# Token shift by DMA inside the attention, and layer norm statistics in two halves

## The chip, the cores and the metric

The kernel runs on one core of a Trainium2 chip. The metric is the device time of one execution in microseconds. The core has TensorE (matmuls and transposes), VectorE, ScalarE and GpSimd, a queue of its own for each of them, and SyncE (SP), whose queue here does nothing but wait for semaphores and issue DMA copies. The page abbreviates them PE (PEld is its weight load), DVE, ACT, POOL and SP.

## The reference, cut to what matters

The whole model is a chain: a layer norm and two windowed transformer layers, a sliding attention, again a layer norm and two windowed layers, then a mixture of experts, a linear attention and a second mixture. Only the windowed layer is touched by the change. There are 4 sequences of 1024 tokens with 128 channels, and a windowed layer is

```
def shift_token(t):
    t1, t2 = jnp.split(t, 2, axis=-1)
    t2 = jnp.pad(t2, ((0, 0), (1, 0), (0, 0)))[:, :-1]
    return jnp.concatenate([t1, t2], axis=-1)

h = shift_token(x)                    # first shift, ahead of the attention
...                                   # q, k, v, rotary, attention over windows of 64
x = x + o @ wo
h = shift_token(x)                    # second shift, ahead of the feed forward
mu = h.mean(-1, keepdims=True)
var = h.var(-1, keepdims=True)
h = (h - mu) / jnp.sqrt(var + 1e-05) * lg + lb
h = h @ w1 + b1
a, g = jnp.split(h, 2, axis=-1)
h = a * jax.nn.gelu(g, approximate=False)
x = x + h @ w2 + b2
```

So the second shift leaves channels 0 to 63 of a token where they are and takes channels 64 to 127 from the token before, zero at the head of a sequence. The statistics and the norm of a token are over its own first half and its neighbour's second half.

## The kernel before, in words

The 4096 tokens lie in 32 tiles (`NT`) of 128 tokens, one token to a partition, eight tiles (`TPB`) to a sequence. `Z` holds the activations, `H` the shifted and later normed ones, `X` the residual stream of the whole model. `windowed` runs `layernorm` and then, for each of two layers, `windowed_prep`, `windowed_attention`, `arrive`, `shift_tokens` and `feed_forward`. It is called twice, so there are four windowed layers in an execution. Every such part is one or more `nc.Block()`: each engine gets its own list of instructions, and a block ends when all its engines have come to their end. Within a block the order on each engine is written out by hand, and semaphores are the only link between engines; `after(eng, name, u)` makes an engine wait until step `name` of tile `u` is done.

`windowed_attention` is a pipeline over tiles, in turns. In turn i TensorE projects tile i+2 and i+3, takes scores of tile i (`scores`), multiplies with the values of tile i-1 (`values`) and projects their output (`y_mm`); VectorE ends the turn with `residual(i-1)`, which adds the output to `Z` and signals `res`. ScalarE's `v_copy(i+1)` writes the values of a tile to `V` (L457), and signals `v`. SP's loop (L645 to L651) copies for each tile u the neighbouring half windows of `V` into `VA`, by two DMAs that signal `va`; `values(u)` waits for them. `V` and `VA` have four slots (`VRING`).

`arrive` is a block in which SP waits for all loads. `shift_tokens` (L959 to L983) builds the shifted tile array: per sequence, TensorE multiplies the second halves of eight tiles by the shift matrix `shm` and adds the product with `cam`, which carries the last token of a tile into the first row of the next; ScalarE copies the four results from PSUM to `H`; VectorE copies the unmoved halves of all tiles from `Z` to `H`.

`feed_forward` is a pipeline over 16 units of two tiles. VectorE takes `bn_stats` of tiles (`stats`, L1083), turns the results of eight tiles into mean and variance (`moments`, L1086 to L1097), GpSimd computes `rstd` (L1015, L1017), and VectorE norms a unit in place (`norm`, L1102). TensorE transposes the unit (`turned`, L1026), ScalarE copies the transposed unit, TensorE multiplies up (`up`, L1035), ScalarE takes gelu, VectorE the product (`product`, L1112), TensorE multiplies down (`down`, L1045), and VectorE adds (`residual`). In step i TensorE does `turned(i)`, `up(i-1)`, `down(i-2)`; `down(i-1)` waits for `product(i-1)` and `residual(i-2)`. VectorE's steps 0 and 1 of every four also take the statistics of four tiles each, and step 1 then does `moments` for the next eight. In the last layer of a pair (`ends`) VectorE also has `half(i)`, which adds half of `Z` to `X`. Ahead of the loop come the statistics of tiles 0 to 7, `moments(0)`, `norm(0)` and `norm(1)`.

Of the kernel before, what the change touches and what calls it, by code (L numbers as in the profile page):

```python
# [12 lines left out]
ALU = mybir.AluOpType  # L13
# [8 lines left out]
P = 128  # L22
# [27 lines left out]
def bass_macaron(nc, x_in, wqkv, qsc, ksc, wo, lng, lnb, w1, b1, w2, awqkv, awout,  # L50
# [4 lines left out]
    with ctx:  # L55
# [161 lines left out]
        def fb(name, shape, dt=F32):  # L217
# [25 lines left out]
        W2 = fb("W2", [P, HC, C])  # L243
        lg = fb("lg", [P, 1])
        lb = fb("lb", [P, 1])
        shm = fb("shm", [P, P])
        cam = fb("cam", [P, P])
        qkrow = fb("qkrow", [P, 2, HD])
        hB = fb("hB", [P, 2, SEQ + 1])
        kRs = fb("kRs", [P, 2, 4, BQ + KRING * P])  # L250
# [11 lines left out]
            "v", "oT", "q_cos", "q_sin", "q_ss", "k_ss", "q_ssm", "k_ssm", "k_norm", "max0", "max1", "rec", "osb", "res",  # L262
            "q_sum", "q_done", "k_rot", "k_done", "va", "vw0", "vw1")}
        n_w = {k: 0 for k in W}
        with nc.Block() as block:
            @block.vector
            def _(dve):

                dve.memset(V[:], 1.0)
                dve.memset(VA[:], 1.0)  # L270
                dve.memset(hT[:], 0.0)
                dve.memset(hB[:], 0.0)
                dve.memset(kRs[:], 0.0)

        def windowed_attention():
# [8 lines left out]

            def landed(u):
                return 32 * (base["va"] + u + 1)

            def after(eng, name, u):

# [6 lines left out]
            with nc.Block() as block:  # L296
# [216 lines left out]
                def _(dve):  # L513
# [58 lines left out]
                    def residual(u):  # L572
                        after(dve, "y_mm", u)
                        nc.vector.tensor_tensor(Z[:, u, :], Z[:, u, :], psO[:, 260:260 + C], ALU.add).then_inc(W["res"], 1)

                    for i in turns:
                        if inside(i + 2):
                            rotary(i + 2, 1, t2, "q_sin", "q_sum")
                        if inside(i):
                            kT_copy(i)  # L580
                        if inside(i + 2):
                            sums(i + 2, 1, "k")
                        if inside(i - 1):
                            reciprocals(i - 1)
                        if inside(i + 2):
                            floor(i + 2, 1, "k")
                        if inside(i - 1):
                            normalise(i - 1)
                        if inside(i + 3):
                            h_copy(i + 3)  # L590
                        if inside(i):
                            neg_max(i, 0)
                            neg_max(i, 1)
                        if inside(i + 2):
                            after(dve, "q_sq", i + 2)
                            rotary(i + 2, 0, t1, "q_cos", "q_done")
                            sums(i + 2, 0, "q")
                            k_norm(i + 2)
                            floor(i + 2, 0, "q")
                        if inside(i - 1):  # L600
                            residual(i - 1)
# [40 lines left out]

                @block.sync
                def _(sp):
                    for u in range(NT):  # L645
                        after(sp, "v", u)
                        if base["va"] + u > 0:
                            sp.wait_ge(W["va"], landed(u - 1))
                        after(sp, "values", u - VRING)
                        sp.dma_start(VA[0:BQ, u % VRING], V[P - BQ:P, (u - 1) % VRING]).then_inc(W["va"], 16)  # L650
                        sp.dma_start(VA[BQ:P, u % VRING], V[0:P - BQ, u % VRING]).then_inc(W["va"], 16)  # L651

        def sliding_attention():

# [36 lines left out]
            with nc.Block() as block:  # L691
# [235 lines left out]
                def _(sp):  # L927
                    for u in range(units):
# [3 lines left out]
                        if u >= 2:  # L932
# [12 lines left out]
        uT = fb("uT", [P, 2, HC, 2 * P])  # L945
        yT = fb("yT", [P, 2, 2 * P])
        mhalf = fb("mhalf", [P, 1])
        sh_done = sem("sh_done")
        n_sh = [0]
        F = {k: sem("f_" + k) for k in ("stats", "spread", "halves", "var", "eps", "rstd", "norm", "t", "yT", "up", "gelu", "u", "down",  # L950
                                        "half", "res")}
        n_f = [0]
        with nc.Block() as block:
            @block.vector
            def _(dve):
                dve.memset(uT[:], 1.0)
                dve.memset(mhalf[:], -0.5)

        def shift_tokens():  # L959

            banks = [psF[:, 0, :], psF[:, 1, :], psF[:, 2, :], psO[:, :]]
            s0 = n_sh[0]
            with nc.Block() as block:
                @block.tensor
                def _(pe):
                    for b in range(BATCH):
                        t = TPB * b

                        nc.tensor.matmul(banks[b][:, :], shm[:], Z[:, t:t + TPB, 64:128], start=True, stop=False)
                        nc.tensor.matmul(banks[b][:, 64:512], cam[:], Z[:, t:t + TPB - 1, 64:128],  # L970
                                         start=False, stop=True).then_inc(sh_done, 1)

                @block.scalar
                def _(act):
                    for b in range(BATCH):
                        act.wait_ge(sh_done, s0 + b + 1)
                        nc.scalar.copy(H[:, TPB * b:TPB * b + TPB, 64:128],
                                       banks[b].rearrange("p (t c) -> p t c", c=64))

                @block.vector  # L980
                def _(dve):
                    nc.vector.tensor_copy(H[:, :, 0:64], Z[:, :, 0:64])
            n_sh[0] += BATCH  # L983

        def feed_forward(ahead, ends):

# [18 lines left out]
            with nc.Block() as block:  # L1005
# [73 lines left out]
                @block.vector  # L1079
                def _(dve):  # L1080
                    def stats(t0, n):
                        for t in range(t0, t0 + n):
                            done = nc.vector.bn_stats(st[:, t, :], H[:, t, :])  # L1083
                        done.then_inc(F["stats"], 1)

                    def moments(g, parts):  # L1086
                        ts = slice(8 * g, 8 * g + 8)
                        dve.wait_ge(F["stats"], parts)
                        nc.vector.tensor_tensor(mean[:, ts], st[:, ts, 1], st[:, ts, 4], ALU.add)
                        nc.vector.tensor_tensor(tmpb[:, ts], st[:, ts, 1], st[:, ts, 4], ALU.subtract)  # L1090
                        nc.vector.tensor_tensor(var[:, ts], st[:, ts, 2], st[:, ts, 5], ALU.add).then_inc(F["spread"], 1)
                        dve.wait_ge(F["spread"], gbase + g + 1)
                        nc.vector.tensor_scalar(mean[:, ts], mean[:, ts], 0.5, None, ALU.mult)
                        nc.vector.tensor_tensor(tmpb[:, ts], tmpb[:, ts], tmpb[:, ts], ALU.mult)
                        nc.vector.tensor_scalar(var[:, ts], var[:, ts], 1.0 / C, None, ALU.mult).then_inc(F["halves"], 1)
                        dve.wait_ge(F["halves"], gbase + g + 1)
                        nc.vector.scalar_tensor_tensor(var[:, ts], tmpb[:, ts], 0.25, var[:, ts], ALU.mult, ALU.add).then_inc(F["var"], 1)  # L1097

                    def norm(i):
                        dve.wait_ge(F["rstd"], gbase + i // 4 + 1)  # L1100
                        for t in (2 * i, 2 * i + 1):
                            last = nc.vector.tensor_scalar(H[:, t, :], H[:, t, :], mean[:, t:t + 1], rstd[:, t:t + 1],  # L1102
                                                           ALU.subtract, ALU.mult)
                        last.then_inc(F["norm"], 1)

# [58 lines left out]
        def windowed_prep(l):  # L1164

            arrive()
            with nc.Block() as block:
                @block.sync
                def _(sp):
                    fetch(sp, [(W2[:], w2[l].rearrange("(a p) n -> p a n", p=P)), (shm[:], shift), (cam[:], carry)])  # L1170

                @block.vector
                def _(dve):
                    nc.vector.tensor_scalar(W1g[:], W1[:], lg[:], None, ALU.mult)
                    tables = comb[:].rearrange("p t x a d -> p (t x) (a d)")
                    nc.vector.tensor_tensor(tables, tables, qkrow[:].rearrange("p a d -> p (a d)").unsqueeze(1)
                                            .to_broadcast([P, 2 * TPB, 2 * HD]), ALU.mult)
                    dve.wait_ge(prep_mm, n_pmm[0] + 1)
                    nc.vector.tensor_tensor(b1f[:], b1c[:], psO[:, 0:2 * HC], ALU.add)

                @block.tensor
                def _(pe):
                    for c in range(2 * HC):
                        last = nc.tensor.matmul(psO[:, c:c + 1], W1[:, c, :], lb[:], start=True, stop=True)
                    last.then_inc(prep_mm, 1)
            n_pmm[0] += 1
# [5 lines left out]
        def windowed(after):  # L1192

            layernorm(X, Z, ahead=windowed_loads(0))
            for l in range(DEPTH):
                windowed_prep(l)
                windowed_attention()
                arrive()
                shift_tokens()
                feed_forward(windowed_loads(l + 1) if l + 1 < DEPTH else after, l + 1 == DEPTH)  # L1200

        def sliding():
# [930 lines left out]
```

## Time and profile before

| | |
|---|---|
| median of 3 runs | 2793.79 us (2791.28 to 2797.43) |
| profiled execution, its own time | 2789.08 us |
| its span, first to last instruction | 2787.3 us |
| mean granted clock of TensorE | 0.912 |
| TensorE busy | 2293.2 us (82%) |
| VectorE busy | 1887.3 us (68%) |
| ScalarE busy | 1465.3 us (53%) |
| GpSimd busy | 1193.3 us (43%) |
| the four windowed attentions start at | 48.2, 430.0, 1327.0 and 1705.0 us |

Times in the profile are microseconds from the span's start. A busy share is an average over stages with different limits. A row of the timeline gives the start, the length from the first to the last of a run of like instructions, engine, line and operation, and in brackets how long the engine had been idle before and what released it. The granted clock is 1.00 at TensorE's full rate (2.4 GHz) and 0.50 at half of it (1.2 GHz).

### The profile page before, as it was taken

The page shows a single profiled execution, that of the slowest core. Times are in us where ns is not written, and L with a number is a line of the kernel's source. Part 1 is how long each engine was busy: PE and PEld are TensorE (multiplying, and loading weights), DVE is VectorE, ACT ScalarE, POOL GpSimd, SP SyncE. Part 2 cuts the span into 40 slices and gives each one's busy share as a digit, 9 for nine tenths or more (in the row PEclk, how much of TensorE's full clock was granted, in tenths as well). Part 3 has the DMA queues.
Part 4 walks back from the last instruction along what each step waited for, and adds up shares of the span by engine and source line. Part 5 has one row for each costly group of instructions (what it writes and reads, how often), then busy time and mean ns, then how long its engine had stood idle before and what let it go on. Part 6 is the DMA issues. An engine that isn't in the chain of part 4 may idle for free. (4 is left out here: it accounts for less than half of the span.)

```text
span 2787.3 us, 77103 instructions
## 1 busy us (share of the span) xinstructions
PE 2293.2 (82%) x28724; PEld 1666.6 (60%) x28724; DVE 1887.3 (68%) x4634; ACT 1465.3 (53%) x4092; POOL 1193.3 (43%) x1220
## 2 busy tenths in 40 slices
PE   2999998999869999996899988999874472996175
PEld 1777685777656777775577766777673251655143
DVE  5777556788555555555778756878566862996882
ACT  2888635888336666665688834888532012332011
POOL 1777415777103333331677713777300182110056
PEclk9999999999989999998999999999995585997577
DMA  2111111111102222222111110111013032002012
GB/s 80 35 33 33 25 39 29 33 33 35 52 6 61 59 57 60 56 58 72 33 33 36 33 39 21 33 33 33 17 34 86 10 42 40 2 2 61 0 28 33
DMA packets 100123, 104.71 MB, mean 38 GB/s; under 512 B 19632, under 2 KB 78000, under 8 KB 98992
## 3 DMA queue, kind: packets, MB, share of 16 engines
q1 hardware_dynamic: 88496, 91.43, 12.7%
q0 software_dynamic: 11264, 8.40, 2.3%
q8 instruction: 234, 3.83, 0.6%
q14 instruction: 129, 1.06, 0.1%
HBM read 27.54 MB, written 12.58 MB: 14 GB/s over the span
## 5 line engine op out<-in xcount | busy, mean ns | idle before, releaser
L606 POOL TENSOR_TENSOR t<-t 128x256 f32<-128x256 f32 x256 | 180.6, 727 | 440.3 <-DVE t L517 440.3
L620 POOL TENSOR_TENSOR t<-qn,comb 128x512 f32<-128x512 f32 x256 | 321.8, 1279 | 0.0
L922 POOL TENSOR_TENSOR qk<-t 128x512 f32<-128x512 f32 x128 | 161.8, 1285 | 355.5 <-issue 294.9
L474 ACT ACTIVATE prob<-psS,negmax 128x128 f32<-128x128 f32 x1024 | 279.3, 392 | 0.1
L526 DVE COPY kRs<-psS 128x512 f32<-128x512 f32 x128 | 88.5, 692 | 212.9 <-PE psS L332 212.9
L873 DVE TENSOR_TENSOR t<-psF,comb 128x1024 f32<-128x1024 f32 x128 | 155.7, 1218 | 99.2 <-PE psF L703 95.0
L1793 POOL DMA_INDIRECT xg<-yd,idx x64 | 62.9, 983 | 331.7 <-DVE idx L1929 314.0
L517 DVE TENSOR_TENSOR t<-psF,comb 128x512 f32<-128x512 f32 x256 | 173.7, 679 | 19.7 <-PE psF L309 13.8
L606 POOL TENSOR_TENSOR qk<-t 128x256 f32<-128x256 f32 x256 | 183.3, 740 | 0.0
L481 ACT COPY probT<-psPO 128x512 f32<-128x512 f32 x256 | 148.9, 583 | 62.1 <-PE psPO L361 61.0
L534 DVE TENSOR_REDUCE ss<-sq 128x8 f32<-128x512 f32 x256 | 172.6, 674 | 9.8 <-ACT sq L434 9.8
L397 PEld LDWEIGHTS psPO<-WO,oT 128*128 128x128 f32 x1024 | 124.7, 192 | 85.6 <-ACT oT L468 85.6
L434 ACT ACTIVATE sq<-psF 128x512 f32<-128x512 f32 x256 | 154.2, 606 | 27.7 <-PE psF L314 23.6
L562 DVE TENSOR_REDUCE negmax<-psS 128x4 f32<-128x512 f32 x256 | 164.4, 683 | 3.6 <-PE psS L351 2.6
L397 PE MATMUL psPO<-WO,oT 128*128 128x128 f32 x1024 | 146.6, 286 | 8.1 <-ACT oT L468 8.1
L309 PE MATMUL psF<-WA,hB 128*128 128x512 f32 x256 | 139.2, 627 | 16.8 <-DVE t L517 12.1
L382 PE MATMUL psPO<-VA,probT 128*64 128x65 f32 x2048 | 146.3, 225 | 5.7 <-issue 5.7
L382 PE MATMUL psPO<-V,probT 128*64 128x65 f32 x2048 | 146.7, 225 | 0.0
L382 PEld LDWEIGHTS psPO<-VA,probT 128*64 128x64 f32 x2048 | 128.9, 137 | 27.7 <-issue 24.0
L318 PE MATMUL psF<-WA,hB 128*128 128x512 f32 x256 | 134.2, 606 | 6.2 <-ACT V L457 6.2
L314 PE MATMUL psF<-WA,hB 128*128 128x512 f32 x256 | 135.7, 612 | 0.0
L628 POOL TENSOR_TENSOR qk<-t,rn 128x512 f32<-128x512 f32 x128 | 134.2, 1048 | 0.0
(307 smaller groups left out, 6210.8 us busy)
## 6 DMA issues: line engine op xcount, KB each, us to landing
VA<-V SPq DMA_DIRECT2D x256, 130.0 KB, 2.4
VW<-V SPq DMA_DIRECT2D x256, 65.0 KB, 2.2
VW<-V SPq DMA_DIRECT2D x256, 32.5 KB, 1.9
comb<-in_rope_a SPq DMA_DIRECT2D x4, 1024.0 KB, 6.5
yd<-Z SPq DMA_DIRECT2D x2, 2048.0 KB, 9.2
WA<-in_wqkv SPq DMA_DIRECT2D x4, 768.0 KB, 4.2
E<-in_ew SPq DMA_DIRECT2D x2, 1024.0 KB, 7.2
acc<-X SPq DMA_DIRECT2D x1, 2048.0 KB, 15.6
```

Of the source, the lines that this page charges most:

```text
L382: last = nc.tensor.matmul(psPO[r:r + BQ, 1 + q, s * (HD + 1):(s + 1) * (HD + 1)], probT[:, q, s, r:r + BQ], v[:, u % VRING, 2 * s + q, :], ...
L397: last = nc.tensor.matmul(psO[:, 260:260 + C], oT[:, c, :], WO[:, c, :], start=(c == 0), stop=(c == 3))
L434: nc.scalar.activation(sq[:, a * GW:(a + 1) * GW], psF[:, a, :], ACT.Square).then_inc(W[x + "_sq"], 1)
L474: last = nc.scalar.activation(prob[:, q, s, :], psS[:, q, s * P:(s + 1) * P], ACT.Exp, bias=negmax[:, q, s:s + 1])
L481: nc.scalar.copy(probT[:, q].rearrange("p s n -> p (s n)"), psP[:, q, :]).then_inc(W[f"pT{q}"], 1)
L517: nc.vector.tensor_tensor(out[:, 0], psF[:, 0, :].rearrange("p (h d) -> p h d", d=HD), comb[:, u % TPB, x, 0].unsqueeze(1).to_broadcast([P ...
L534: nc.vector.tensor_reduce(ss[:, a * HG:(a + 1) * HG], sq[:, a * GW:(a + 1) * GW] .rearrange("p (h d) -> p h d", d=HD), AX.X, ALU.add).then ...
L562: nc.vector.tensor_reduce(negmax[:, q, :], psS[:, q, :].rearrange("p (s n) -> p s n", n=P), AX.X, ALU.max, negate=True).then_inc(W[f"max{q ...
L606: return nc.gpsimd.tensor_tensor(out[:, a, :, 32 * h:32 * h + 32], x[:, a, :, 32 * h:32 * h + 32], y[:, a, :, 32 - 32 * h:64 - 32 * h], AL ...
L620: last = nc.gpsimd.tensor_tensor(out[:, 1], qn[:, 1], comb[:, u % TPB, x, 1].unsqueeze(1) .to_broadcast([P, HG, HD]), ALU.mult)
L873: nc.vector.tensor_tensor(out[:], psF[:, 0:2, :].rearrange("p a (h d) -> p a h d", d=HD), comb[:, u // 2 % TPB, x].unsqueeze(2).to_broadca ...
L922: last = nc.gpsimd.tensor_tensor(qk2[:, u % 2, :, :, 32 * h:32 * h + 32], t1[:, :, :, 32 * h:32 * h + 32], t2[:, :, :, 32 - 32 * h:64 - 32 ...
```

## The change

`shift_tokens` goes, and with it the matrices `shm` and `cam` and their loads. The second shift is done by DMA from `Z` to `H`, on SP's queue within the attention: after the `VA` copies of tile u, SP does `shift(u - 4)`, and at the end the last four tiles. `shift(t)` waits for the residual add of tile t and for the landing of the copies of tile t-1, then issues a copy of 127 rows of 64 channels (`H[1:P]` from `Z[0:P-1]`) and, but for the head of a sequence, one of a single row from the tile before. VectorE clears the rows at the heads of sequences at the start of the attention. The unmoved half is no longer copied: statistics and norm read it from `Z`. So each tile has two `bn_stats` of 64 channels and two norms of 64 channels, and `moments` combines four partial means and variances where it had two.

```
+        moved = sem("moved")
+            m0 = n_moved[0]
+            n_moved[0] += 16 * (2 * NT - BATCH)
+            def moved_by(t):
+                return m0 + 16 * (2 * t - (t + TPB - 1) // TPB)
...
+                    nc.vector.memset(H[0:1, :, 64:128].rearrange("p (b t) c -> p b t c", t=TPB)[:, :, 0, :], 0.0)
                     for i in turns:
...
+                    def shift(t):
+                        after(sp, "res", t)
+                        if moved_by(t) > 0:
+                            sp.wait_ge(moved, moved_by(t))
+                        sp.dma_start(H[1:P, t, 64:128], Z[0:P - 1, t, 64:128]).then_inc(moved, 16)
+                        if t % TPB:
+                            sp.dma_start(H[0:1, t, 64:128], Z[P - 1:P, t - 1, 64:128]).then_inc(moved, 16)
+
                     for u in range(NT):
                         after(sp, "v", u)
...
                         sp.dma_start(VA[BQ:P, u % VRING], V[0:P - BQ, u % VRING]).then_inc(W["va"], 16)
+                        if u >= 4:
+                            shift(u - 4)
+                    for t in range(NT - 4, NT):
+                        shift(t)
...
-        def shift_tokens():
...
                     def stats(t0, n):
+                        dve.wait_ge(moved, n_moved[0] - 16 * (2 * (NT - t0 - n) - (NT - t0 - n) // TPB))
                         for t in range(t0, t0 + n):
-                            done = nc.vector.bn_stats(st[:, t, :], H[:, t, :])
+                            nc.vector.bn_stats(st4[:, t, 0, :], Z[:, t, 0:64])
+                            done = nc.vector.bn_stats(st4[:, t, 1, :], H[:, t, 64:128])
...
                     def moments(g, parts):
-                        nc.vector.tensor_tensor(mean[:, ts], st[:, ts, 1], st[:, ts, 4], ALU.add)
-                        nc.vector.tensor_tensor(tmpb[:, ts], st[:, ts, 1], st[:, ts, 4], ALU.subtract)
-                        nc.vector.tensor_tensor(var[:, ts], st[:, ts, 2], st[:, ts, 5], ALU.add).then_inc(F["spread"], 1)
+                        parts4 = st4[:, ts].rearrange("p t a (k c) -> p t (a k) c", c=3)
+                        nc.vector.tensor_reduce(mean[:, ts], parts4[:, :, :, 1], AX.X, ALU.add)
+                        nc.vector.tensor_reduce(var[:, ts], parts4[:, :, :, 2], AX.X, ALU.add).then_inc(F["spread"], 1)
                         dve.wait_ge(F["spread"], gbase + g + 1)
-                        nc.vector.tensor_scalar(mean[:, ts], mean[:, ts], 0.5, None, ALU.mult)
-                        nc.vector.tensor_tensor(tmpb[:, ts], tmpb[:, ts], tmpb[:, ts], ALU.mult)
-                        nc.vector.tensor_scalar(var[:, ts], var[:, ts], 1.0 / C, None, ALU.mult).then_inc(F["halves"], 1)
+                        nc.vector.tensor_scalar(mean[:, ts], mean[:, ts], 0.25, None, ALU.mult).then_inc(F["halves"], 1)
+                        nc.vector.tensor_scalar(var[:, ts], var[:, ts], 1.0 / C, None, ALU.mult)
                         dve.wait_ge(F["halves"], gbase + g + 1)
+                        nc.vector.tensor_tensor(dev[:, ts], parts4[:, :, :, 1], mean[:, ts].unsqueeze(2).to_broadcast([P, 8, 4]),
+                                                ALU.subtract).then_inc(F["dev"], 1)
+                        dve.wait_ge(F["dev"], gbase + g + 1)
+                        nc.vector.tensor_tensor(dev[:, ts], dev[:, ts], dev[:, ts], ALU.mult).then_inc(F["square"], 1)
+                        dve.wait_ge(F["square"], gbase + g + 1)
+                        nc.vector.tensor_reduce(tmpb[:, ts], dev[:, ts], AX.X, ALU.add).then_inc(F["sum"], 1)
+                        dve.wait_ge(F["sum"], gbase + g + 1)
                         nc.vector.scalar_tensor_tensor(var[:, ts], tmpb[:, ts], 0.25, var[:, ts], ALU.mult, ALU.add).then_inc(F["var"], 1)
...
                         for t in (2 * i, 2 * i + 1):
-                            last = nc.vector.tensor_scalar(H[:, t, :], H[:, t, :], mean[:, t:t + 1], rstd[:, t:t + 1],
+                            nc.vector.tensor_scalar(H[:, t, 0:64], Z[:, t, 0:64], mean[:, t:t + 1], rstd[:, t:t + 1],
+                                                    ALU.subtract, ALU.mult)
+                            last = nc.vector.tensor_scalar(H[:, t, 64:128], H[:, t, 64:128], mean[:, t:t + 1], rstd[:, t:t + 1],
                                                            ALU.subtract, ALU.mult)
...
-                    fetch(sp, [(W2[:], w2[l].rearrange("(a p) n -> p a n", p=P)), (shm[:], shift), (cam[:], carry)])
+                    fetch(sp, [(W2[:], w2[l].rearrange("(a p) n -> p a n", p=P))] )
...
                 arrive()
-                shift_tokens()
                 feed_forward(windowed_loads(l + 1) if l + 1 < DEPTH else after, l + 1 == DEPTH)
```

## Rows read from the trace of the kernel before

**Rows 1.** Windows: stretch, its length, busy per engine (instructions), granted clock, DMA.
```profile
480.00:488.33 8.33, 8.33 (x106) 6.15 (x105) 6.55 (x15) 6.96 (x20) 6.22 (x8) 1.00 0.14 32
...
732.47:738.00 5.53, 4.98 (x15) 3.88 (x16) 3.91 (x21) 2.03 (x3) 1.38 (x2) 0.55 0.81 297
...
742.00:796.00 54.00, 54.00 (x341) 49.97 (x341) 35.77 (x119) 20.53 (x53) 3.79 (x4) 1.00 0.00 1
```

**Rows 2.** Timeline of VectorE at the hand-over of the first, second and fourth layer.
```profile
338.11 0.29 DVE L574 TENSOR_TENSOR Z<-Z,psPO 128x128 f32<-128x128 f32 x1 [3.74 <-PE psPO L397]
...
349.60 1.64 DVE L1083 BATCH_NORM_STATS2 st<-H 128x6 f32<-128x128 f32 x8 [9.26 <-PEq L963]
...
718.53 0.29 DVE L574 TENSOR_TENSOR Z<-Z,psPO 128x128 f32<-128x128 f32 x1 [2.58 <-PE psPO L397]
719.53 1.23 DVE L982 COPY H<-Z 128x2048 f32<-128x2048 f32 x1 [0.72 <-PEq L119]
727.13 1.65 DVE L1083 BATCH_NORM_STATS2 st<-H 128x6 f32<-128x128 f32 x8 [6.37 <-PEq L963]
...
1992.01 0.29 DVE L574 TENSOR_TENSOR Z<-Z,psPO 128x128 f32<-128x128 f32 x1 [2.58 <-PE psPO L397]
...
2000.60 1.65 DVE L1083 BATCH_NORM_STATS2 st<-H 128x6 f32<-128x128 f32 x8 [6.37 <-PEq L963]
```

**Rows 3.** Timeline of the second layer's feed forward up to TensorE's first transpose.
```profile
728.81 0.17 DVE L1089 TENSOR_TENSOR mean<-st 128x8 f32<-128x8 f32 x1
728.90 0.17 DVE L1090 TENSOR_TENSOR tmpb<-st 128x8 f32<-128x8 f32 x1
...
729.53 0.17 DVE L1097 SCALAR_TENSOR_TENSOR var<-tmpb,var 128x8 f32<-128x8 f32 x1
...
731.81 1.11 DVE L1102 TENSOR_SCALAR H<-H,mean,rstd 128x128 f32<-128x128 f32 x4 [2.11 <-POOL rstd L1017]
732.47 0.69 PE L1026 MATMUL psPO<-idt,H 128*128 128x128 f32 x2 [6.25 <-DVE H L1102]
```

**Rows 4.** Timeline of an attention turn, VectorE and SP; last, line L651 over the execution (duration ns min/median/max).
```profile
487.79 0.27 DVE L574 TENSOR_TENSOR Z<-Z,psPO 128x128 f32<-128x128 f32 x1
...
492.00 0.46 SPq L650 DMA_DIRECT2D VA<-V  x1
492.50 0.60 SPq L651 DMA_DIRECT2D VA<-V  x1
...
L651 SPq DMA_DIRECT2D VA<-V x128: 584/597/2024, 60.5 to 1974.5; - x128
```

**Rows 5.** Timeline of the second layer's preparation and the attention's first transpose.
```profile
426.84 0.62 DVE L1174 TENSOR_SCALAR W1g<-W,lg 128x768 f32<-128x768 f32 x1 [0.70 <-PEq L119]
427.37 2.28 DVE L1176 TENSOR_TENSOR comb<-comb,qkrow 128x2048 f32<-128x2048 f32 x1
427.75 0.42 SPq L108 DMA_DIRECT2D cam<-in_carry  x1
429.57 0.15 DVE L1179 TENSOR_TENSOR b1f<-b1c,psPO 128x6 f32<-128x6 f32 x1
...
430.03 0.30 PE L301 MATMUL psPO<-idt,Z 128*128 128x128 f32 x1 [1.73 <-PEq L1167]
```

**Rows 6.** DMA view: issues, KB each, us from issue to landing; a queue's packets, MB, share.
```profile
trilm<-in_tril SPq DMA_DIRECT2D x1, 64.0 KB, 1.9
...
yd<-Z SPq DMA_DIRECT2D x2, 2048.0 KB, 9.2
...
q0 software_dynamic: 11264, 8.40, 2.3%
```

**Rows 7.** Timeline of a feed forward turn with moments, second layer, VectorE and TensorE.
```profile
755.13 1.26 DVE L1112 SCALAR_TENSOR_TENSOR uT<-psF,b1f,gl 128x256 f32<-128x256 f32 x3
...
756.32 0.41 DVE L1126 SCALAR_TENSOR_TENSOR X<-psPO,X 128x256 f32<-128x256 f32 x1
756.65 0.59 DVE L1102 TENSOR_SCALAR H<-H,mean,rstd 128x128 f32<-128x128 f32 x2
...
757.84 1.50 PE L1045 MATMUL psPO<-W,uT 128*128 128x128 f32 x12
```

More of the change, by code:

```diff
@@ L245, in bass_macaron @@
         lb = fb("lb", [P, 1])
-        shm = fb("shm", [P, P])
-        cam = fb("cam", [P, P])
         qkrow = fb("qkrow", [P, 2, HD])
@@ L264, in bass_macaron @@
         n_w = {k: 0 for k in W}
+        moved = sem("moved")
+        n_moved = [0]
         with nc.Block() as block:
@@ L947, in bass_macaron @@
         mhalf = fb("mhalf", [P, 1])
-        sh_done = sem("sh_done")
-        n_sh = [0]
-        F = {k: sem("f_" + k) for k in ("stats", "spread", "halves", "var", "eps", "rstd", "norm", "t", "yT", "up", "gelu", "u", "down",
+        st4 = fb("st4", [P, NT, 2, 6])
+        dev = fb("dev", [P, NT, 4])
+        F = {k: sem("f_" + k) for k in ("dev", "square", "sum", "stats", "spread", "halves", "var", "eps", "rstd", "norm", "t", "yT", "up", "gelu", "u", "down",
                                         "half", "res")}
@@ L957, in _ @@
                 dve.memset(mhalf[:], -0.5)
-        def shift_tokens():
[L961 to L983, printed above, removed]
         def feed_forward(ahead, ends):
```

## The prediction, made before the changed kernel was run

> **What bounds the kernel now.** I read the page's busy shares, then the stretches around the four places where the shift runs, since an average over stages decides nothing. In the windowed attention a turn of one tile takes 8.33 us and TensorE is busy for all of it; in the steady feed forward it is again busy for the whole window, at granted clock 1.00 [rows 1]. Both loops are TensorE's: other engines' work there is free until it makes TensorE wait. Between them stands a hand-over without loop work. In the second of the four layers the last residual add of the attention ends at 718.82, and the first `bn_stats` of the feed forward starts at 727.13: 8.31 us, in which TensorE does the shift's matmuls and nothing else. In the first layer it is 338.40 to 349.60, 11.20 us, in the fourth 1992.30 to 2000.60, 8.30 us, in the third as in the fourth [rows 2]. In sum 36.1 us. Then TensorE still waits for statistics, moments, GpSimd's `rstd` and the first norm, until 732.47 [rows 3].
>
> **Removed: the block of `shift_tokens`.** VectorE's copy of the unmoved half (1.23 us) lies beside the matmuls; these and ScalarE's last copy set the length. What stays of a hand-over is the ends of two blocks (the attention's and the small one of `arrive`): from 718.82 to the copy's start at 719.53, 0.71 us [rows 2].
>
> SP is new there. The attention's block cannot end before SP has issued the copies of tile 31, and they wait for its residual add. Two issues in a row took 0.46 and 0.60 us, 0.50 us apart [rows 4]: 1.10 us, plus some 0.05 for the semaphore. Nothing waits for their landing: `stats(0, 4)` asks for tiles 0 to 3 only. New hand-over 0.71 + 1.15 = 1.86, and 36.1 - 4 x 1.86 = **28.7 us saved**. Bounds: with 0.42 us an issue, as a load took [rows 5], 1.6 each, 29.7 saved; with both issues at the 2.02 us of the slowest second VA issue [rows 4], 4.8 each, 16.9 saved. I take the median issues, because SP has nothing else under way then.
>
> The loads of `shm` and `cam`, two issues a layer, go too; SP issues them under VectorE's 2.28 us product of the tables [rows 5]: nothing. The `memset` (one partition, 256 elements, by the element rate below under 0.3 us) stands at the attention's start, where VectorE waits for TensorE's first transpose: nothing; uncovered, 1 us in four layers.
>
> **Moved: the shift into the attention, on SP's queue.** Per layer 32 copies of 127 rows of 256 bytes and 28 of one row. Queued behind them on SP are the next tile's VA copies, and `values` on TensorE waits for those. SP issues VA at 492.00 and is free 1.1 us later for the rest of the turn [rows 4]; another pair fits. After VA(u) comes shift(u-4). The residual add at 487.79 is that of tile u-3, a turn newer than needed [rows 4], so this wait is open when SP reaches it. The other, for the landing of shift(u-5), is open if a copy lands within a turn of 8.33 us. VA(u) is read by `values(u)` two turns after its issue, which covers a small delay.
>
> How long does a copy take? A 64 KB load of 128 rows landed after 1.9 us [rows 6]; a copy shared by 16 DMA engines is about that. If 127 rows can't be shared, one engine moves them all. The price of a row: 2 MB in 512-byte rows is 256 on each of 16 engines, and `yd` landed after 9.2 us, so (9.2 - 1.9) / 248 = 29 ns [rows 6]. 1.9 + 127 x 0.029 = 5.6 us, below 8.33. Bound from below: 1.9 us. From above: GpSimd's gathers and scatters, 2.3% of 16 x 2787.3 us over 11264 packets, 91 ns each [rows 6]: 1.9 + 11.6 = 13.5 us, and SP would pace the attention. It decides at (8.33 - 1.9) / 127 = 51 ns a row. I take 29 ns: plain copies on the same queue, of rows half as long. So: nothing.
>
> The Trainium skill, "DMA: Bandwidth & Descriptors", section "Why a DMA increments its semaphore by 16 and not by 1", speaks against this edit: a copy is spread over the largest count up to 16 that divides its slowest dimension, and 127 partitions go to one engine. No row of before has such a copy. Shared, a landing would be 1.9 us, by the page's rule 5.6; the sum is the same by both.
>
> **Added: half-width statistics and norm.** Prices are start to start.
> - `bn_stats`, 128 wide: 1.65 / 8 = 0.20 us [rows 2]. VectorE's element rate from two shapes: 8 wide 0.09 us apart [rows 3], 256 wide 0.33 [rows 7], 1.0 ns an element. 64 wide: 0.20 - 0.06 = 0.14. A tile costs 0.28 for 0.20: +0.08.
> - `tensor_scalar` with column operands, 128 wide: (1.11 - 0.59) / 2 = 0.26 [rows 3, 7]; 768 wide, 0.53 [rows 5]; slope 0.42 ns. 64 wide: 0.23. A tile costs 0.46 for 0.26: +0.20.
> - `moments`: from 728.81 to 729.70, 0.89 us, seven instructions in three dependent steps [rows 3]. New: nine in six steps. A dependent step costs its duration and some 0.03 us; 8 elements take 0.17, 32 by the element rate 0.19 to 0.21. 0.11 + 0.22 + 0.20 + 0.24 + 0.22 + 0.22 + 0.17 = 1.4: +0.5.
>
> On the path ahead of the first transpose lie eight tiles of statistics (+0.64), one `moments` (+0.5) and the first pair's norm (+0.4): 1.54 us, times four **6.2 us lost**. The second pair's norm is covered by the first transpose and ScalarE's copy of it.
>
> In the steady loop only the turns with `moments` are tight. In the last layer of a pair VectorE goes into `product` at 755.13 with no idle time, the residual behind it ends at 756.73, and TensorE's `down` starts at 757.84: 1.1 us of slack, 1.0 after the semaphore [rows 7]. New work in such a turn: norm +0.4, statistics +0.32, moments +0.5 = 1.2. TensorE waits 0.2 us, in two turns (a third lies in the start, where TensorE is behind anyway) of two layers: **0.8 us lost**. The other layers lack the 0.33 us `half` of that turn: nothing. Bounds: with no gain from half width (norm +0.26, statistics +0.20 a tile) the start costs 0.52 + 1.6 + 0.5 = 2.6 us and the turns wait 0.8 in four and 0.4 in four more: 10.5 + 4.8 = 15 us. If halves cost half, only `moments` is left: 2 us. I take the slopes, since they come from the same kinds of instruction.
>
> **The sum.** 28.7 - 6.2 - 0.8 = 21.7 us off. The profiled execution took 2789.08 us (span 2787.3), so 2767.4 for its like; the median of the runs is 4.7 us higher, 2793.8, so **2772 us**.
>
> TensorE's clock is left out of the sum. It stands at 0.55 in the 5.5 us after the restart at 732.47 [rows 1]; TensorE had then been idle for 6.25 us [rows 3]. After the change it idles some 9 us and will restart at the low level as well. A low stretch longer or shorter by 1 us is 0.5 us of work, so +-2 us in four layers.
>
> **Rivals.**
> 1. *SP's queue paces the attention (slower).* Place: the wait for `moved` ahead of each shift, with the VA copies behind it. For it: that the bulk price holds for a lone DMA engine is shown by no row. Against: 29 ns is far from 51. At 66 ns a landing takes 10.3 us, 2.0 over the turn; 12 us of slack go first, then 30 x 2.0 - 12 = 48 us a layer, 190 in all: about 2960 us. If the copies are shared out after all, it is dead.
> 2. *The block's end waits for the last copies to land (no change).* A hand-over is then 0.05 + 0.5 + 5.6 + 0.7 = 6.9 us, and 20 us of the gain go: 2792 us. Against: TensorE's next block began at 430.03, 0.3 us after VectorE's last instructions and hardly later than a load issued at 427.75 can land [rows 5].
> 3. *Halves cost like wholes.* 28.7 - 15 = 13.7 off: 2780 us. For it: an instruction's fixed part is most of a narrow one. Against: the slopes.
>
> **How the numbers follow.** Forecast 0.74, rival 3 0.14, rival 1 0.07, rival 2 0.05. The range reaches from the cheapest hand-over with cheap halves (29.7 - 2 = 27.7 off, 2766, less 2 us of clock) to rival 3 and 2 us of clock: 2764 to 2782. It leaves out rivals 1 and 2. This kernel can be told from no change by about 0.2%, 5.6 us: the forecast and rival 3 are faster (0.88), rival 2 the same (0.05), rival 1 slower (0.07).
>
> **What the profile after would show.** The four gaps from the last residual add to the first `bn_stats` near 1.9 us, with two SP issues in each. The residual adds of the attention still 8.33 us apart; the long H copy landing after 5.6 us if one engine carries it, after 2 if 16 do. `bn_stats` 0.14 us apart, norms 0.23, `moments` 1.4 us. TensorE idle about 9 us ahead of its first transpose, and up to 0.2 us ahead of some `down`. Wrong would be turns over 8.4 us (rival 1), gaps of 6 us and more (rival 2), or an SP issue of the long copy that takes microseconds.

## The result, and the profile after

The changed kernel takes 2768.7 us, median of 6 runs (2766.47 to 2770.68), beside 2791.2 for 6 runs of the kernel before (2787.95 to 2797.43). The ratio is 0.9916, with a 95% interval of 0.9903 to 0.9929: 0.84% faster, which is well beyond the 0.2% that can be told from no change. The forecast was 2772.0 with 2764 to 2782. The profiled execution took 2766.47 us, span 2764.7, where the prediction's sum gave 2767.4.

The hand-over of the first layer, VectorE's timeline after. Below the ends of the statistics, the start and end of `moments` and the first norm:

```profile
335.52 0.29 DVE L580 TENSOR_TENSOR Z<-Z,psPO 128x128 f32<-128x128 f32 x1 [2.58 <-PE psPO L403]
338.47 0.23 DVE L1077 BATCH_NORM_STATS2 st<-Z 128x6 f32<-128x64 f32 x1 [2.66 <-DMA H<-Z]
338.61 0.21 DVE L1078 BATCH_NORM_STATS2 st<-H 128x6 f32<-128x64 f32 x1
...
340.38 0.21 DVE L1078 BATCH_NORM_STATS2 st<-H 128x6 f32<-128x64 f32 x1
340.62 0.20 DVE L1085 TENSOR_REDUCE mean<-st 128x8 f32<-128x32 f32 x1
...
341.83 0.17 DVE L1098 SCALAR_TENSOR_TENSOR var<-tmpb,var 128x8 f32<-128x8 f32 x1
344.13 0.32 DVE L1103 TENSOR_SCALAR H<-Z,mean,rstd 128x64 f32<-128x64 f32 x1 [2.13 <-POOL rstd L1010]
344.36 0.31 DVE L1105 TENSOR_SCALAR H<-H,mean,rstd 128x64 f32<-128x64 f32 x1
```

From the end of the last residual add to the first `bn_stats` it is 2.66 us, where before it was 11.20 [rows 2]. The view puts this wait down to the DMA copies into `H`, but `stats(0, 4)` asks only for tiles 0 to 3, copied more than 200 us earlier; what ends is the attention's block and that of `arrive`. The other three are 2.64, 2.65 and 2.66; in the fourth layer, for instance:

```profile
1973.88 0.29 DVE L580 TENSOR_TENSOR Z<-Z,psPO 128x128 f32<-128x128 f32 x1 [2.58 <-PE psPO L403]
1976.83 0.23 DVE L1077 BATCH_NORM_STATS2 st<-Z 128x6 f32<-128x64 f32 x1 [2.66 <-DMA H<-Z]
```

SP's timeline over the end of the first attention: the shifts of tiles 29 and 30, then that of tile 31, then the first load of the next block.

```profile
326.32 0.62 SPq L656 DMA_DIRECT2D H<-Z  x1
327.00 0.54 SPq L658 DMA_DIRECT2D H<-Z  x1
329.94 0.62 SPq L656 DMA_DIRECT2D H<-Z  x1
330.61 0.88 SPq L658 DMA_DIRECT2D H<-Z  x1
335.84 0.62 SPq L656 DMA_DIRECT2D H<-Z  x1
336.51 0.87 SPq L658 DMA_DIRECT2D H<-Z  x1
338.43 0.36 SPq L108 DMA_DIRECT2D WA<-in_wqkv  x1
```

Two things stand in it. The shifts of tiles 29 and 30 stand 3.62 us apart, and that of tile 28 begins 3.61 us ahead of them, at 322.71: here no turn is left to hold them apart, only the wait for the landing of the tile before. So a pair of copies has landed about 3.6 us after its first issue began, where 5.6 was assumed. And the hand-over can be read off: residual's end 335.81, SP's two issues to 337.38 (1.57 us), first `bn_stats` at 338.47 (1.09 us later).

Two residual adds in the middle of the second attention are 8.34 us apart (8.33 before), with SP's pair of shift issues behind the pair of `VA`:

```profile
485.36 0.27 DVE L580 TENSOR_TENSOR Z<-Z,psPO 128x128 f32<-128x128 f32 x1
493.70 0.28 DVE L580 TENSOR_TENSOR Z<-Z,psPO 128x128 f32<-128x128 f32 x1
```

```profile
490.11 0.59 SPq L666 DMA_DIRECT2D VA<-V  x1
490.80 0.65 SPq L656 DMA_DIRECT2D H<-Z  x1
491.50 0.85 SPq L658 DMA_DIRECT2D H<-Z  x1
```

The windows view after (columns as in [rows 1]), for such a turn, for the time ahead of the first transpose, and for the steady feed forward:

```profile
480.50:488.83 8.33, 8.33 (x111) 6.11 (x107) 6.64 (x15) 6.96 (x21) 6.28 (x8) 1.00 0.17 40
...
338.47:345.20 6.73, 0.03 (x1) 0.03 (x1) 4.42 (x29) 0.00 (x0) 1.92 (x2) 0.50 0.82 298
...
731.00:785.00 54.00, 54.00 (x340) 49.78 (x340) 40.80 (x157) 20.18 (x52) 3.81 (x4) 1.00 0.00 1
```

TensorE is still busy for all of the turn, and for all 54 us of the steady loop, though VectorE now works 40.8 us there; it was 35.8 in a window of like length [rows 1].

**Where the time came from.** Over the four layers, profiled execution against profiled execution: the hand-overs went from 36.13 to 10.61 us (-25.5). The stretch from the first `bn_stats` to TensorE's first transpose is 6.70 us in each layer where it was 5.35 (+5.4). The rest of the feed forwards went from 287.5 to 286.8 (-0.7) and the attentions, each with its preparation, from 1166.7 to 1166.2 (-0.5), with single layers up to 2.6 us to either side. That makes -21.3; the span fell by 22.6, and the other 1.3 lie in stages that the change does not touch: 0.8 between the second and the third layer, 0.5 behind the fourth. I have no cause for these 1.3.

TensorE's clock has a share in the 25.5. The first hand-over of the kernel before took 2.9 us more than the others because its matmuls ran in part at the lower level: the granted clock was 0.71 over it and 1.00 over the second, and TensorE was busy for 9.57 us in place of 6.68 (windows view, columns as in [rows 1]):

```profile
338.40:349.60 11.20, 9.57 (x16) 4.07 (x16) 1.23 (x2) 2.35 (x4) 0.00 (x0) 0.71 0.00 0
718.82:727.13 8.31, 6.68 (x16) 2.96 (x16) 1.23 (x2) 2.35 (x4) 0.00 (x0) 1.00 0.00 0
```

With all four blocks at 1.00 the saving would be an estimated 4 x 8.3 - 10.6 = 22.6 us. Such stretches come and go between executions: among 17 runs of the kernel before, the seven with a mean clock of 0.914 or more took 2781.7 to 2788.8 us, the nine with 0.912 or less 2790.1 to 2797.3. In the changed kernel the last turn of the attention takes 6.97 us at clock 1.00 and 8.16 at 0.79, in two layers each.

### The profile page after: what moved, and what is told of

The parts are those of the page before. It is cut to its first block and busy times, and to the rows that moved or that the text cites. A ratio compares the mean times of both kernels' runs of the same rounds, so it can differ in the third digit from the quotient of the medians.

```text
span 2764.7 us, 77546 instructions
## 1 busy us (share of the span) xinstructions
PE 2259.1 (82%) x28660; PEld 1652.1 (60%) x28660; DVE 1925.5 (70%) x4906; ACT 1455.9 (53%) x4076; POOL 1193.0 (43%) x1220
```

## The experiments

Each changes the changed kernel, but for the first, which changes the kernel before.

**The halves alone.** Statistics, `moments` and norm in halves, with `shift_tokens` left as it was but for VectorE's copy of the unmoved half:

```
 def shift_tokens():          # block: TensorE and ScalarE as before
-    nc.vector.tensor_copy(H[:, :, 0:64], Z[:, :, 0:64])
...
-    done = nc.vector.bn_stats(st[:, t, :], H[:, t, :])
+    nc.vector.bn_stats(st4[:, t, 0, :], Z[:, t, 0:64])
+    done = nc.vector.bn_stats(st4[:, t, 1, :], H[:, t, 64:128])
...                           # moments and norm as in the change
```

> The kernel before with the shift left on TensorE and ScalarE, but statistics and norm in two halves (first halves read from Z, VectorE's copy of them dropped). If the change is worth the hand-over less the halves, this kernel pays the halves alone: start of the feed forward 4.7 to 5.65 us and first norm to first transpose 0.66 to 1.04 us, so 4 x 1.35 = 5.4 us slower than before, up to 6.2 with late turns (ratio 1.002). Rival, that the halves cost more than the start shows (late products stalling TensorE): 10 us and more slower. Rival, that halves cost nothing on the path: no change.

Measured: 2797.8 us (12 runs) beside 2792.05 (17 runs), ratio 1.0027, interval 1.0012 to 1.0042: the medians are 5.8 us apart, and the interval is 3.4 to 11.7 us. The edges of the start are those of the changed kernel: 5.64 to 5.67 us to the first norm (4.68 before), 1.04 to the transpose (0.66 before). The hand-overs stay at 8.3 us in two layers (granted clock 1.00) and 10.0 in the two others (0.83), one here:

```profile
336.81 0.29 DVE L574 TENSOR_TENSOR Z<-Z,psPO 128x128 f32<-128x128 f32 x1 [2.58 <-PE psPO L397]
347.11 0.23 DVE L1082 BATCH_NORM_STATS2 st<-Z 128x6 f32<-128x64 f32 x1 [10.01 <-PEq L965]
```

The prediction's two losses, 6.2 + 0.8 = 7.0, lie in the interval; the edges of the start alone make 5.4. The interval is too wide to tell these two apart. Rival 3's 15 lies outside it. The gain of the whole change is the hand-over's alone.

**The last tile's two copies after the block.** They go to the head of SP's list in the feed forward; nothing there needs them before the last statistics.

```
-                    for t in range(NT - 4, NT):
+                    for t in range(NT - 4, NT - 1):
                         shift(t)
...
+                    sp.wait_ge(moved, n_moved[0] - 32)
+                    sp.dma_start(H[1:P, NT - 1, 64:128], Z[0:P - 1, NT - 1, 64:128]).then_inc(moved, 16)
+                    sp.dma_start(H[0:1, NT - 1, 64:128], Z[P - 1:P, NT - 2, 64:128]).then_inc(moved, 16)
                     fetch(sp, ahead)
```

> The changed kernel with the two copies of tile 31 moved from the end of SP's list in the attention to the head of SP's list in the feed forward. If the hand-over of 2.65 us is 1.57 us of SP's two issues and 1.1 us of block ends, it falls to 0.7 to 1.1 us, 4 x 1.6 to 1.9 = 6.4 to 7.8 us off the changed kernel (2768.7 to about 2761.5). If the 0.4 us by which the block ends are longer than before belong to the issues too, the gap is 0.7; if they belong to something else, 1.1. Rival, that the block's end waits for a landing of an earlier copy or that VectorE waits in stats for one: the gap stays at 2.6.

Measured: 2761.3 us (5 runs), 7.4 below the changed kernel; the ratio to the 17 runs of the kernel before is 0.9893, interval 0.9871 to 0.9915. VectorE's timeline at the same place:

```profile
337.76 0.29 DVE L580 TENSOR_TENSOR Z<-Z,psPO 128x128 f32<-128x128 f32 x1 [3.63 <-PE psPO L403]
338.77 0.23 DVE L1080 BATCH_NORM_STATS2 st<-Z 128x6 f32<-128x64 f32 x1 [0.73 <-PEq L119]
```

The gap is 0.72 us in three layers, the price of the block ends that the prediction read in [rows 2], and 1.07 in the third layer, for which no cause is shown. So in three layers all 1.93 us between 2.65 and 0.72 come with the two issues, though they last 1.57. The other 0.36 are gone with them.

**How many DMA engines carry the long copy.** Three kernels copy 112, 113 or 61 rows in place of 127, and leave the other rows of `H` unshifted. 112 is 16 x 7; 113 and 61 are prime, and so is 127.

```
-                        sp.dma_start(H[1:P, t, 64:128], Z[0:P - 1, t, 64:128]).then_inc(moved, 16)
+                        sp.dma_start(H[1:113, t, 64:128], Z[0:112, t, 64:128]).then_inc(moved, 16)
```

> The changed kernel, long copy of 112 rows (16 x 7) in place of 127, so 15 rows of every tile stay unshifted (left out), and H is cleared once at the start. At the end of the attention SP issues a copy as soon as the one before has landed; with 127 rows these issues are 3.62 us apart, 0.67 us of it the first issue. If 127 rows run on one DMA engine and 112 are shared by 16, the distance falls to about 0.67 + 2.0 = 2.7 us and the issue itself gets cheaper. If 127 rows are shared as well, it stays at 3.6 less a tenth.

> As the 112-row kernel with one row more: 113 is prime, so if the count of engines is what divides the rows, all 113 go to one engine. 112 rows gave 2.29 us from one tile's copies to the next at the end of the attention, 127 rows 3.61. Theory of one engine: 3.4 to 3.5 us, and the issue of the long copy back from 0.51 to 0.62 us. Rival, that the length falls with the rows and the engines share them: 2.3 us.

> The same with 61 rows, prime again. It gives the price of a row on a lone engine: (3.61 - x) / 66. By my theory of 13 ns a row 2.75 us, unless the single-row copy behind it (0.67 + 1.75 = 2.4 us) ends last. At the 29 ns of the prediction it would be 1.7, which the single-row copy lifts to 2.4.

Measured, one run of each: 2773.5, 2766.0 and 2768.5 us, beside 2766.5 to 2770.7 for the changed kernel; single totals tell nothing here. What tells is the distance between the shifts at the attention's end. SP's timeline, first with 112 rows:

```profile
324.26 0.51 SPq L657 DMA_DIRECT2D H<-Z  x1
324.82 0.59 SPq L659 DMA_DIRECT2D H<-Z  x1
326.55 0.51 SPq L657 DMA_DIRECT2D H<-Z  x1
```

With 113 rows:

```profile
324.56 0.62 SPq L657 DMA_DIRECT2D H<-Z  x1
325.23 0.52 SPq L659 DMA_DIRECT2D H<-Z  x1
327.98 0.62 SPq L657 DMA_DIRECT2D H<-Z  x1
```

With 61 rows:

```profile
325.82 0.61 SPq L657 DMA_DIRECT2D H<-Z  x1
326.48 0.52 SPq L659 DMA_DIRECT2D H<-Z  x1
328.50 0.60 SPq L657 DMA_DIRECT2D H<-Z  x1
```

One row more, from 112 to 113, takes the distance from 2.29 to 3.42 us, and 61 rows take 2.68, more than 112. So the size of the count does not decide it. The trace's records of single DMA packets show what does: with 127, 113 and 61 rows the packets of 256 bytes start 14 ns apart, one after another, and with 112 rows 1 ns apart (medians over these copies), so that many run at once. With 112 rows the long copy lands 1.9 us after its issue and the single row after 1.7 (DMA view, medians); the 2.29 us are then those of the single row, issued 0.56 us after the long copy and landed 1.7 later. The Trainium skill, "DMA: Bandwidth & Descriptors", section "Why a DMA increments its semaphore by 16 and not by 1", has the number of engines follow from the divisors of such counts, and these runs agree with it. A row on the lone engine costs (3.61 - 2.68) / 66 = 14 ns; from 113 to 127 rows, (3.61 - 3.42) / 14 = 14 ns. The prediction had taken 29.

**How far the attention is from SP's bound.** Each long copy is issued three times, or six times, the further ones to a spare tile:

```
                         sp.dma_start(H[1:P, t, 64:128], Z[0:P - 1, t, 64:128]).then_inc(moved, 16)
+                        for k in range(2):      # 5 in the second kernel
+                            sp.dma_start(spare[1:P, k, :], Z[0:P - 1, t, 64:128]).then_inc(moved, 16)
```

> The changed kernel with each long copy issued three times, twice to a spare tile: 381 rows on one engine. At 13 ns a row the copies of a tile land after 6.8 us, below the turn of 8.33: residual adds stay 8.33 us apart. But the last tiles can't catch up (turns of 7 us and less against 6.8 us a tile, and five copies behind the last residual add), so each hand-over grows by up to 9 us: 2769 to 2805. Rival, price of 29 ns a row: 12.9 us a tile, the attention slows to that, 2769 + some 4 x 100 = 3150.

> Six times: 762 rows. SP's issues of a turn are 2 x 0.55 + 6 x 0.65 + 0.9 = 5.9 us, below the turn, so only the landing can slow it. At 13 ns a row 11.7 us a tile: residual adds go from 8.33 to about 11.7 us apart once the slack of two turns is used, some 80 us a layer, 3090 us in all. Rival, that SP's wait does not hold up VA in a way that matters: turns stay at 8.33 and only the hand-over grows.

Measured, one run of each: 2833.3 and 3399.0 us. With three copies the turns of the attention stay as they were (residual adds at 299.73 and 308.13, and 256.8 to 258 us from the first residual add of an attention to its last), while the tail's distance is 7.19 us and the hand-overs are 18.1 to 19.6. SP's timeline of it, in the tail:

```profile
328.14 0.60 SPq L657 DMA_DIRECT2D H<-Z  x1
328.78 2.62 SPq L659 DMA_DIRECT2D spare<-Z  x2
331.45 1.73 SPq L661 DMA_DIRECT2D H<-Z  x1
335.32 0.60 SPq L657 DMA_DIRECT2D H<-Z  x1
```

The forecast time was 2805, 28 us less: the last tiles' copies queue up one behind another at the end of the block, and the issues themselves grow (2.62 us for two: over the execution 0.6 to 1.0 for the first and 1.4 to 2.1 for the second; 1.73 for the single row). The hand-overs grew by 16 us on average, where up to 9 had been expected. With six copies SP sets the pace:

```profile
182.34 0.65 SPq L657 DMA_DIRECT2D H<-Z  x1
183.03 8.06 SPq L659 DMA_DIRECT2D spare<-Z  x5
191.13 1.73 SPq L661 DMA_DIRECT2D H<-Z  x1
...
194.96 0.65 SPq L657 DMA_DIRECT2D H<-Z  x1
```

The waits of this kernel from 150 to 350 us (engine, line, what it waited for: us in total, times, longest) have TensorE's `values` on the `VA` copies behind the shifts, a wait of which the kernel before has none:

```profile
PE psPO L389 <- DMA VA<-V: 48.5, 15, 4.3
```

So TensorE does come to wait for `VA`, as rival 1 had it, but SP is held up mostly at another place than rival 1's. Of the 12.62 us of a turn SP spends 10.4 in the issues of the shift, which stall, and only some 0.8 in the wait for the landing. The expectation, 5.9 us for all issues of a turn, missed this. The four distances lie on a line: 61 rows 2.68, 127 rows 3.61, 381 rows 7.19, 762 rows 12.62, which is 14 ns a row and 1.8 us besides. This kernel was expected at 3090 us and took 309 more. From the first residual add to the last its attentions take 363 us each where the changed kernel's take 257, and its hand-overs 53.6 where they were 2.65: 4 x 106 + 4 x 51 = 628 us, and 2766 + 628 is 3394 of the 3399.

**The start of the feed forward inside the attention.** The hand-over is now small, and what stays of TensorE's idle time is statistics, `moments`, `rstd` and first norms. For tiles 0 to 7 all of their inputs are ready long before the attention's end, so they go into its last three turns, and tile 31's copies behind the block as above:

```
+                        if i == NT:
+                            norm(0)
+                            norm(1)
                         if inside(i - 1):
                             residual(i - 1)
+                        if i == NT - 2:
+                            stats(0, 4)
+                        if i == NT - 1:
+                            stats(4, 4)
+                            moments(0, 2 * gb0 + 2)
...                           # GpSimd, after its loop over tiles: rstd of tiles 0 to 7
...                           # feed_forward: VectorE's list without these five calls
```

> The version of the last copy moved, and in addition statistics and moments of tiles 0 to 7, their rstd on GpSimd and the norms of the first two units moved into the last three turns of the attention, where VectorE is idle for 3 us a turn. If the start of the feed forward (5.65 + 1.04 us a layer) is all that stood between hand-over and first transpose, 4 x 6.7 = 27 us go beside the 6 to 8 of the last copy, and TensorE's pause falls from 9.7 to some 3 us, so the stretch at half clock may go too (up to 2.4 us a layer): 2768.7 - 34 = 2735, to 2725 with the clock. Rival: the added work on VectorE makes the last turns late (each by the 1.0, 2.4 and 1.8 us of it, less idle time), and half the gain is given back: about 2750.

Measured: 2731.6 us (5 runs), ratio 0.9784, interval 0.9762 to 0.9806: 60 us under the kernel before and 37 under the changed one, 30 of them beyond what tile 31's copies gave. It is the best version of this study. VectorE's timeline and TensorE's, at the first layer's end of the attention:

```profile
334.71 0.32 DVE L306 TENSOR_SCALAR H<-Z,mean,rstd 128x64 f32<-128x64 f32 x1 [0.47 <-POOL rstd L702]
...
338.08 0.29 DVE L619 TENSOR_TENSOR Z<-Z,psPO 128x128 f32<-128x128 f32 x1 [1.49 <-PE psPO L442]
```

```profile
339.09 0.66 PE L1076 MATMUL psPO<-idt,H 128*128 128x128 f32 x2 [1.05 <-PEq L119]
```

The norms are done before the last residual add, and TensorE's first transpose starts 0.72 us after it (1.07 in one layer). In the changed kernel that was 9.3 us. Four times 8.5 is 34, and that with the scatter is the 37. The last turn of the attention is 6.97 us long in two layers, as before, so the added work does not show in it; in the two others it is 8.1 to 8.2, as in some layers of every kernel here. The further gain from the clock, up to 10 us, that had been thought possible did not come (see the last section).

## Why the prediction was right

The time, 2768.7 for 2772.0, came out by the reason given, and with compensating errors in the sizes. Point by point:

- **The hand-over.** The mechanism was right: the block of the shift goes, two block ends and SP's issues stay. The size was off: 2.65 us for 1.86, so 25.5 saved and not 28.7. Two terms were too low. The two issues take 1.57 us with their semaphore and gap, where 1.15 was read from a pair of shared copies [rows 4]; the long copy's issue takes 0.62 and the single row's behind it 0.87. With a shared long copy (112 rows) they take 0.51 and 0.59, and the hand-over is 2.27 us, which the two sizes add up to: 1.18 + 1.09. And from SP's last issue to VectorE's first instruction it is 1.09 us, not 0.71. In the runs with 112 rows (issue's end 339.65, `bn_stats` 340.74) and with three copies (354.77, 355.86) it is 1.09 too. What this 1.09 consists of was not split further; the run with the last copies moved shows only that it falls back to 0.72 with the issues gone, in three of four layers. And the 36.1 us that the prediction took the hand-overs to be hold 2.9 us of a lower clock in one execution, which the prediction did not name. That leaves the mechanism as it is, but a part of the close agreement is luck.
- **The start of the feed forward.** 5.4 us lost for 6.2. `bn_stats` of half width are 0.126 us apart, from 338.61 to 340.38 in 14 steps, for 0.14. `moments` takes 1.38 us, from 340.62 to 342.00, for 1.4. The norms are 0.22 to 0.23 apart for 0.23. The slopes by width held; rival 3, that halves cost like wholes, would have had 10.5 us here, and the run with the halves alone excludes it too (its whole cost was 5.8 us, not 15).
- **The late turns.** 0.8 us had been set for waits of TensorE ahead of `down`; there are none. The waits over the execution, kernel before and then after:

```profile
PE psPO L1045 <- DVE X L1126: 3.4, 2, 1.7
PE psPO L1045 <- DVE Z L1129: 3.4, 2, 1.7
```

```profile
PE psPO L1038 <- DVE X L1129: 3.4, 2, 1.7
PE psPO L1038 <- DVE Z L1132: 3.3, 2, 1.7
```

They are the same four, one at the end of each feed forward. In the turn with `moments` of the second layer, after the change, the product's three parts begin at 741.68 and `down` at 743.49, 1.8 us later, where it was 2.7 [rows 7]: 0.9 of the 1.1 us of slack is used up, not 1.2.

```profile
741.68 1.26 DVE L1115 SCALAR_TENSOR_TENSOR uT<-psF,b1f,gl 128x256 f32<-128x256 f32 x3
...
743.49 1.50 PE L1038 MATMUL psPO<-W,uT 128*128 128x128 f32 x12
```

- **The attention untouched.** Right, and with more room than was thought: a turn is 8.33 us, the pair lands in 3.6 and not in 5.6, and the row costs 14 ns against the 51 that the prediction worked out. The price from `yd` [rows 6] was twice too high; those rows are twice as long. Rival 1's outcome is real, and six copies instead of one bring it about, though mainly by stalled issues and not by its wait.
- **Rival 2, that the block end waits for the landing.** It fell. The next block starts 2.6 us after the first of the last two issues (335.84 to 338.47), before the 3.6 that the pair needs to land; in the packet records the last row of the long copy starts at 338.88, when `bn_stats` is already at work. And the 1.09 us after the last issue are the same with the long copy shared by many engines (112 rows) and with three long copies on one.
- **TensorE's idle time** ahead of the first transpose was forecast at about 9 us and is 9.7; the `memset` lies in VectorE's idle time at the attention's start, and in the first layer the transposed tile's copy behind it starts at 48.68, with nothing late (48.65 before).
- **The errors** net out: 3.2 too much gained at the hand-over, 0.8 too much lost at the start, 0.8 that was not lost in the late turns, and 2.5 of scatter and unexplained rest in the other direction. Together that is 0.9, the 2767.4 less the 2766.47 measured. The closeness of the total is partly luck; the single sizes are right to within 3.2 us. Of the 3.3 us between the forecast 2772.0 and the median 2768.7, 2.6 are the kernel before: its median was 2793.8 over the 3 runs that the forecast started from and is 2791.2 over 6.

## What to carry to other kernels

Read a hand-over between stages as a chain of its own (last result, last issue, block end, first work), and price each issue by its shape: here a copy on one engine with a single row behind it took 1.5 us of issuing, a shared one 1.1. Work that only needs early tiles does not belong behind the hand-over; in the idle time of the last turns no cost of it shows, and moving it was worth more (30 us) than the change itself (23 us). Ahead of a new wait in a queue, compute the price at which it would decide, as the 51 ns a row here: then an uncertain price need not be known well. And where one of several like stretches in a trace is longer than the rest, read its clock before its excess is counted as gain.

## What the runs showed of the hardware that had not been expected

- One row more can be slower by 1.1 us: a pair with 113 rows lands after 3.42 us, with 112 after 2.29. With 61, 113 or 127 rows the packets go one after another, 14 ns for a row of 256 bytes.
- The issue of a copy also depends on this: 0.60 to 0.63 us at the hand-overs with 61, 113 or 127 rows, 0.51 with 112. A single row issued behind 127 rows took 0.84 to 0.87 us there, behind 113 rows 0.76 to 0.79, behind 112 shared rows 0.58 to 0.59, and behind 61 rows 0.52. (Ahead of the hand-over it also took 0.54 behind 127 rows, at 327.00.)
- An issue stalls when much is queued on the lone engine: behind 127 rows the next long issue took 0.6 to 1.0 us, behind 254 rows 1.7 (median; 1.4 to 2.1), and in the kernel with six copies the further ones took 1.76 us each (median), five issues together 8.06. 127 rows at 14 ns are 1.78 us, about the same.
- TensorE, restarted after 9.7 us without work, works at a granted clock of 0.52 (near its lower level of 1.2 GHz) for the 5.53 us from 345.17; in the other three layers the 5.5 us from the restart have 0.64, 0.64 and 0.51. Before the change, with 6.25 us without work, they had 0.67, 0.55, 0.50 and 0.58. The longer wait cost nothing that shows. Where the wait was cut to 1.05 us, in the last kernel, the clock had already been 0.56 from 334 to 338 us; the next 4 us of the first layer had 0.50 and the 4 after that 0.66. So in this run the shorter wait did not bring the full clock back.
